# Negated scaled row maxima of a top-32 search: made by ScalarE in place of VectorE

## The diff under test

`nm1` is written by a ScalarE copy with a scale at the start of `exp1`, in place of a VectorE multiplication at the end of piece 0. ScalarE waits for the maxima of both halves before it, and for its own result after it. VectorE waits, ahead of piece 0 of a search, until `nm1` of the search before has been made.

```diff
                 def exp1(n):
+                    for n2 in (2 * n, 2 * n + 1):
+                        act.wait_ge(top_found, found_before[n2, 0] + len(THIRDS[n2 % 3]["tiles"]))
+                    nc.scalar.activation(nm1[:, :, :], top8[:, :, :, 0, 0], ACT.Copy, scale=-SCALE
+                                         ).then_inc(neg_max1, 1)
                     act.wait_ge(neg_max1, n + 1)
...
                 def search(n, piece):
                     both = (2 * n, 2 * n + 1)
                     if piece == 0:
+                        if n:
+                            dve.wait_ge(neg_max1, n)
                         for n2 in both:
                             dve.wait_ge(scored1, n2 + 1)
                             find(n2, 0)
-                        for n2 in both:
-                            dve.wait_ge(top_found, found_before[n2, 0] + len(THIRDS[n2 % 3]["tiles"]))
-                        nc.vector.tensor_scalar(nm1[:, :, :], top8[:, :, :, 0, 0], -SCALE, None, ALU.mult
-                                                ).then_inc(neg_max1, 1)
```

## The program it belongs to

```python
scores = jnp.einsum('bhqd,bhkd->bhqk', q, k) / math.sqrt(D_HEAD)   # 16 heads of 8
scores = jnp.where(causal, neg_inf, scores)
vals, idx = jax.lax.top_k(scores, K_S)                             # K_S = 32
masked = jnp.full_like(scores, -jnp.inf)
masked = jnp.put_along_axis(masked, idx, vals, axis=-1, inplace=False)
attn = jax.nn.softmax(masked, axis=-1)
out = jnp.einsum('bhqk,bhkd->bhqd', attn, v)
```

## Where the time went without the edit

| what | value |
|---|---|
| median of 3 runs | 1977.49 us (1976.68 to 1977.64) |
| the profiled execution's own time, and its span | 1973.77 us, 1971.9 us |
| PE busy | 1587.0 us (80%) |
| VectorE (DVE) busy | 1480.8 us (75%) |
| ScalarE (ACT) busy | 1377.7 us (70%) |
| GpSimd (POOL) busy | 996.3 us (51%) |
| mean granted TensorE clock | 0.894 of full speed |

### Its profile

How to read it: one execution, slowest core, us unless ns; L and a number is a source line. 1 busy time by engine, 2 the same in 40 slices (tenths; PEclk the granted TensorE clock), 3 DMA queues, 4 the chain that set the end, 5 groups by cost and what they waited for, 6 DMA issues and landing times.

```text
span 1971.9 us, 37979 instructions
## 1 busy us (share of the span) xinstructions
PE 1587.0 (80%) x12094; PEld 1153.6 (58%) x12094; DVE 1480.8 (75%) x6699; ACT 1377.7 (70%) x2782; POOL 996.3 (51%) x897
## 2 busy tenths in 40 slices
PE   4699988988898898899898889765888888896343
PEld 3455555655556556656555555554777787884232
DVE  5224788977877888986886888789677768888674
ACT  2356877876876886885786687545798889895442
POOL 2352732642462472381363255223778777773663
PEclk9899999999998999998999999856899999995555
DMA  4231121121130120121112012001222222210111
GB/s 158 58 125 39 49 92 29 50 101 23 40 117 9 48 101 24 45 92 44 39 48 93 29 42 109 4 12 44 74 68 80 71 79 69 73 62 20 41 45 31
DMA packets 42920, 117.03 MB, mean 59 GB/s; under 512 B 7425, under 2 KB 16402, under 8 KB 41938
## 3 DMA queue, kind: packets, MB, share of 16 engines
q1 hardware_dynamic: 27312, 74.87, 11.6%
q0 software_dynamic: 12928, 38.55, 6.2%
q10 hardware_dynamic: 2482, 1.19, 0.2%
HBM read 102.00 MB, written 46.66 MB: 75 GB/s over the span
## 4 chain that ended last, share of the span: by engine, by line
PE 32%; DVE 23%; ACT 16%; issue 13%; POOL 12%; DMA 0%; DVEq 0%; ACTq 0%; POOLq 0%
DVE xr L1364 7%; DVE top L1357 6%; PE ps L808 5%; DVE mx L1332 4%; POOL hb L1631 3%; PE ps L936 3%; ACT e L1147 3%; PE ps L898 3%; PE ps L886 2%; POOL w L1732 2%; ACT L1147 2%; DVE e L1371 2%; PE ps L799 2%; POOL slots_x L1720 1%; PE ps L838 1%
## 5 line engine op out<-in xcount | busy, mean ns | idle before, releaser
L1631 POOL TENSOR_TENSOR hb<-hb,gate 128x512 f32<-128x512 f32 x240 | 309.4, 1299 | 241.3 <-ACT hb L1100 240.1
L1364 DVE MATCH_REPLACE8 xr<-top,xr 128x96 f32<-128x96 f32 (+6 forms) x1344 | 402.6, 307 | 0.0
L1357 DVE MAX8 top<-xr 128x8 f32<-128x96 f32 (+6 forms) x1344 | 355.9, 311 | 8.2 <-DVE att L1409 7.0
L808 PE MATMUL ps<-hb,w 128*128 128x512 f32 x544 | 280.8, 606 | 0.0
L1332 DVE TENSOR_REDUCE mx<-ps 128x2 f32<-128x512 f32 x256 | 163.8, 687 | 144.2 <-PE ps L886 140.1
L1769 POOL TENSOR_TENSOR q<-full,high 128x256 fp32r<-128x256 f32 x64 | 46.9, 733 | 374.8 <-ACT high L1202 369.6
L1100 ACT ACTIVATE hb<-ps,b 128x512 f32<-128x512 f32 x272 | 182.5, 683 | 64.7 <-PE ps L801 63.3
L1371 DVE SCALAR_TENSOR_TENSOR e<-xr,e 128x448 f32<-128x448 f32 (+1 forms) x164 | 144.4, 880 | 100.1 <-ACT e L1147 97.2
L799 PE MATMUL ps<-xhi,w1hi 128*128 128x512 f32 x272 | 175.4, 645 | 15.3 <-ACT hb L1100 8.0
L1147 ACT ACTIVATE e<-ps,nm 128x32 f32<-128x32 f32 (+7 forms) x512 | 150.0, 388 | 23.0 <-DVE xr L1364 21.9
L907 PE MATMUL ps<-ident,e 128*128 128x128 f32 x768 | 135.6, 306 | 29.4 <-DVE e L1371 21.4
(11 more groups left out here) (252 smaller groups left out, 4286.7 us busy)
## 6 DMA issues: line engine op xcount, KB each, us to landing
gate<-gates_t SPq DMA_DIRECT2D x120, 256.0 KB, 3.2
raw<-in_w_dram SPq DMA_DIRECT2D x1, 2176.0 KB, 14.4
w<-in_w_dram SPq DMA_DIRECT2D x1, 2176.0 KB, 17.7
xall<-in_x_dram SPq DMA_DIRECT2D x4, 512.0 KB, 7.1
out_dram<-xall SPq DMA_DIRECT2D x8, 256.0 KB, 2.3
slots_x<-g,idx POOLq DMA_INDIRECT x64
w<-slots_y,slots POOLq DMA_INDIRECT x64, 2.5
wq<-in_wq_dram ACTq DMA_DIRECT2D x2, 256.0 KB
```

Of the source, the lines that this page charges most:

```text
L808: nc.tensor.matmul(ACC, w2[:, t, :], hb[:, t % HB, :], start=(t == 0), stop=False).then_inc(down_done, 1)
L1357: nc.vector.max(top, src).then_inc(top_found, 1)
L1364: nc.vector.match_replace(rest, top, src, TAKEN).then_inc(top_taken, 1)
L1631: nc.gpsimd.tensor_tensor(h, h, gate[:, e % 4, :], ALU.mult).then_inc(gated, 1)
```

## Expected

No single engine was taken to bound the kernel: the chain that ended last ran through PE 32%, VectorE 23%, ScalarE 16%. 15 us off and 6 us back made net 9 us off: 1968 us, range 1953 to 1981 us.

## Timing with the edit

About level: a run takes 0.44% less time than it did.

| | before | after |
|---|---|---|
| median of 20 runs each | 1975.51 us | 1965.29 us |
| lowest to highest | 1965.28 to 1979.9 us | 1960.47 to 1973.71 us |
| span of the profiled execution | 1971.9 us | 1964.5 us |

The ratio after to before is 0.9956, with a 95% interval of 0.9944 to 0.9968: about 9 us faster.

The account below looks back on a forecast made before the run.

Parts of the forecast that it names:

- The mean is a real gain.: VectorE's 96 removed multiplications: their 576 ns mean, including some wait, was taken to vanish whole, 55.3 us busy.
- 66 us times VectorE's 23% is 15 us.: VectorE's removed multiplications, 55.3 us busy plus 10.7 us idle before them, times VectorE's share of the chain: 15 us off.
- weighs more: In the last 272 us, replacements and searches for eight maxima alone are 27% of the chain, so VectorE counts more there.
- Some 40 us times ScalarE's 16% gives 6 us back.: ScalarE's 96 added operations, 0.3 to 0.6 us each, 29 to 58 us, part hidden: 6 us back.
- the 297 ns of its model: ScalarE's 128x4 square root, the nearest row, taken as the time of each added operation before the wait for its result.
- The sum: Whole kernel: 15 us off for VectorE, 6 us back for ScalarE, net 9 us off, 1968 us.
- VectorE's new wait should cost nothing.: VectorE's wait for the last search's product costs nothing; the scores it waits for already come behind those exponentials.
- The way to the other side: ScalarE pays 15 of 58 us, VectorE's gain mostly becomes waits for exponentials (5 of 15 us arrive): 1987 us, slower 0.16.

## Looking back

### Why the prediction was right in its time, and where its steps missed

**The time.** 1968 us was forecast for a kernel of 1977.49 us, 9 us off. Measured were 9 us (ratio 0.9956, 0.9944 to 0.9968), 1965.29 us in the median. Main cause: VectorE's multiplication of six elements, 576 ns on average, left VectorE's queue, and in the first layer (up to about 1290 us) VectorE's time is on the path. With the multiplication kept on VectorE as well, and read by nobody, the kernel took 0.9996 of before (0.9979 to 1.0013): the gain was gone.

**"The mean is a real gain."** The prediction saw that 576 ns was far too long for six elements, took a wait to be in it, and counted on that wait to vanish. That held. In the trace of before the multiplication took 172 ns with GpSimd idle and 696 ns on average when it started beside a GpSimd operation, up to 2.37 us; nearly all of the long ones ended 25 to 40 ns behind a GpSimd operation. With the multiplication replaced, in its place on VectorE, by a negated maximum, which took 202 to 205 ns every time, the kernel took 0.9967 of before (0.9953 to 0.998). That is three quarters of the full gain, with an interval from a good third to all of it. The wait did not move on to the next operation: the replacements behind it took the same time with and without GpSimd beside them (in that kernel the first ones of 256 elements 414 and 415 ns). The Trainium skill says why (SBUF — State Buffer, section "Who interferes with whom"): VectorE and GpSimd share one pair of SBUF ports under an exclusive lock, held for a whole instruction; on this chip a `tensor_scalar` can run in a mode that takes the pair, a `tensor_reduce` cannot. The trace agrees, by 696 against 172 ns and by the reductions' 202 to 205 ns.

**"66 us times VectorE's 23% is 15 us."** The size came near: with the product made by no engine the kernel was 19 us faster (13 to 25; ratio 0.9903, 0.9872 to 0.9935), and 15 lies inside. The step itself failed: it spread one share of the chain over the whole program and added that VectorE "weighs more" in the last 272 us. The searches do not gain alike. Made by ScalarE in the first layer's searches alone, the kernel took 0.9932 of before (0.9912 to 0.9952); in the second layer's alone, 0.9997 (0.9974 to 1.002); and with no engine making them in the second layer's, 0.999 (0.9973 to 1.0006). So the first layer's 54 searches carry the gain. Their multiplications took 24.1 us with 6.2 us of idle time before them, and the trace without any product was 21 us ahead when the expert network began, two thirds of that. The other 42 carry nothing that could be told (5 us would have escaped), though their multiplications were longer (836 ns on average between 1300 and 1700 us). There VectorE runs ahead and waits for ScalarE's exponentials: of its time between 1300 and 1700 us 22.7 us were removed, and its waits for exponentials and for TensorE grew by 26.8 us. The chain did show VectorE's searches in the last 272 us at 27%, but a chain names who was last, not how close the next one stood.

**"Some 40 us times ScalarE's 16% gives 6 us back."** About 10 us came back: 19 us without any product against 9 us for the full move. Put together, the two intervals give 4 to 17 us, so the 6 us are not excluded, but both factors were off. ScalarE's own time was far below 40 us. The operation took 209 ns, not the 297 ns of its model, in over 80 of the 96 searches it started while the operation before it was still ending, and ScalarE's busy time rose by 11.3 us. From the end of ScalarE's operation in front of a search's exponentials to the first exponential, the trace shows on average 1.00 us before and 1.10 us after in the first layer, 0.10 us more in each search (in the 40 with a table load in between 1.31 and 1.41 us, as the median). The forecast was 0.3 to 0.6 us. So by this estimate nearly all of a small cost came back, and not a sixth of a large one. The cost is not a constant either. With VectorE's multiplication still in place, ScalarE's 96 operations cost nothing that can be measured (0.9996); with it gone, they are seen. Why is open. It is not that they filled ScalarE's waits for VectorE's searches: these were 25.3 us before and still 24.1 us with the product made by both engines.

**The sum came out by luck.** The gain was forecast 4 us too low and what comes back 4 us too low; the two cancelled. Each of them is within its interval, so the sizes alone don't tell a miss from chance; the places where the time is won, and ScalarE's 11 us in place of 40, do.

**"VectorE's new wait should cost nothing."** The trace bears it out: the waits in front of the searches for maxima are put down to VectorE's own results and TensorE's scores, none to ScalarE's product (in front of the first searches of the scores VectorE sat idle 7.9 us before and 10.7 us after).

**The way to the other side** named longer waits for exponentials as the risk. They came, 42.7 us of them (97.2 to 139.9 us), but 34.9 us of these behind 1280 us, where there was nothing to gain and nothing to lose.

Open: whether the first layer's searches alone on ScalarE beat the full move. Their ratios are 0.9932 (0.9912 to 0.9952) and 0.9956 (0.9944 to 0.9968). In the one trace of the former the lead held from the start of the expert network (11.2 us) to the end (12.9 us), in the one of the full move it fell from 16.4 to 7.4 us; with ScalarE making them in the second layer alone the times showed no such loss (0.9997).

### What to carry to other kernels

When a tiny operation has a mean far above its shortest, look at what the other engines do during the long ones: here the excess was a wait for GpSimd, and another form of the same operation on the same engine won three quarters of what moving it won (by the intervals, a good third to all). Price an off-load stage by stage, by the idle time that the relieved engine has behind the removed work; a share of the whole chain averages stages that return two thirds with stages that return nothing. What the receiving engine pays did not show here while the old cost was still there, and showed once it was gone.

### What the runs showed of the hardware

- A VectorE multiplication by a constant, 128x6, SBUF to SBUF, is held for the rest of a GpSimd operation on tensors: 171 to 173 ns with GpSimd idle, up to 2.37 us beside a GpSimd subtraction of 128x1024; 38 of the 42 that took over 350 ns ended 25 to 40 ns after GpSimd's operation did. Three that started inside a GpSimd gather by index, at least 0.65 us before its end, were not held (173 ns each).
- A VectorE maximum over 128x48 in SBUF (202 to 205 ns, 96 times), the searches for eight maxima and the replacements show no such wait (the eight maxima of 256 elements took 406 ns beside GpSimd and 407 ns without).
- The multiplication by a mask that ends each search (`e<-xr,e`, two inputs in SBUF, 128x448 or 128x384) shows it too. In the kernel before it took 595 ns on average with GpSimd idle at its start and 1083 ns with GpSimd busy, at most 3.59 us, and the 58 that took over 750 ns all ended 0.41 to 0.49 us after the end of a GpSimd operation. It is 144.4 us of VectorE's time, more than twice the multiplication that was moved. No run tried to free it.
- ScalarE's copy with a scale of 128x6, SBUF to SBUF, took 195 to 300 ns (median 206 ns).
